# Two of four token norms moved from ScalarE to VectorE, in an interleaved network on one core

**Profiler page.** The page is one execution under the profiler, slowest core; times in us unless marked ns, Lnnn a source line. Parts: engine busy times, 40 slices in busy tenths (PEclk is TensorE's granted clock), DMA queues, the critical chain, the costliest instruction groups (busy, mean ns, idle before and its releaser), DMA issues.

```text
span 2998.7 us, 51624 instructions
## 1 busy us (share of the span) xinstructions
PE 2255.1 (75%) x18248; PEld 1642.6 (55%) x18248; DVE 1662.2 (55%) x4552; ACT 1456.3 (49%) x3110; POOL 947.9 (32%) x1509
## 2 busy tenths in 40 slices
PE   5556467698778876987779877887689779846866
PEld 1045246366656565665656665656566666524734
DVE  6811335366547573757366754757375836574643
ACT  5721112344446453645455544645374446445765
POOL 0000000103632172316331453227231733164253
PEclk9998788899889997999889988999799989857755
DMA  2246747672566436752575356634674267501200
GB/s 110 97 140 139 191 137 181 159 217 98 141 145 185 131 120 136 209 172 73 130 202 164 120 137 155 181 114 134 147 198 157 96 135 200 164 0 32 68 17 17
DMA packets 318363, 401.11 MB, mean 134 GB/s; under 512 B 242254, under 2 KB 283484, under 8 KB 288732
## 3 DMA queue, kind: packets, MB, share of 16 engines
q1 hardware_dynamic: 318108, 397.81, 48.4%
HBM read 322.22 MB, written 75.50 MB: 133 GB/s over the span
## 4 chain that ended last, share of the span: by engine, by line
PE 39%; DVE 17%; DMA 15%; issue 11%; POOL 9%; ACT 5%; SPq 3%; POOLq 0%; DVEq 0%; ACTq 0%
PE bank L917 8%; DMA bands<-arena 6%; DVE arena L1615 5%; PE bank L938 5%; PE bank L1028 3%; DVE arena L1447 3%; DMA arena<-x_in 3%; PE bank L1018 3%; POOL second_ln_scale L804 3%; DMA arena<-scores_hat 2%; POOL arena L821 2%; DVE gn_stats L1489 2%; PE bank L898 2%; PE bank L1007 2%; DMA arena<-bands 2%
## 5 line engine op out<-in xcount | busy, mean ns | idle before, releaser
L917 PE MATMUL bank<-arena 128*98 128x168 f16 x5040 | 452.8, 252 | 88.0 <-issue 71.7
L917 PEld LDWEIGHTS bank<-arena 128*98 128x98 f16 x5040 | 429.5, 135 | 118.6 <-issue 111.3
L938 PE MATMUL bank<-arena 128*32 128x224 f32 (+1 forms) x3264 | 362.6, 490 | 82.2 <-DMA arena<-bands 82.2
L821 POOL CAST arena<-arena 128x512 fp8e5<-128x512 f16 x336 | 280.7, 848 | 423.0 <-DVE arena L1707 422.8
L1335 ACT ACTIVATE arena<-bank 128x512 f16<-128x512 f32 x336 | 195.6, 594 | 277.7 <-DVE arena L1707 151.2
L938 PEld LDWEIGHTS bank<-arena 128*32 128x32 f32 x3264 | 175.5, 128 | 257.4 <-issue 244.2
L1254 ACT ACTIVATE arena<-arena,second_ln_shift,second_ln_scale 128x96 fp8e5<-128x96 f32 (+1 forms) x672 | 257.5, 457 | 30.3 <-POOL second_ln_shift L808 30.1
L1615 DVE SCALAR_TENSOR_TENSOR arena<-arena,taps 96x3136 f32<-96x3136 f32 x72 | 252.4, 3506 | 0.5
L779 POOL TENSOR_TENSOR arena<-arena,inv 112x294 f32<-112x294 f32 x112 | 88.9, 794 | 457.1 <-DVE inv L1568 457.1
L804 POOL TENSOR_TENSOR second_ln_scale<-second_ln_scale,kept 128x4 f32<-128x4 f32 x168 | 204.6, 1218 | 14.0
L803 POOL TENSOR_SCALAR second_ln_scale<-second_ln_mean_var 128x4 f32<-128x4 f32 x168 | 82.1, 489 | 378.0 <-DVE second_ln_mean_var L1640 372.9
(11 more groups left out here) (197 smaller groups left out, 4747.0 us busy)
## 6 DMA issues: line engine op xcount, KB each, us to landing
arena<-bands SPq DMA_DIRECT2D x112, 1344.0 KB, 6.1
arena<-taps_hat SPq DMA_DIRECT2D x80, 1029.0 KB, 5.0
scratch<-arena SPq DMA_DIRECT2D x224, 96.0 KB, 2.3
arena<-x_in SPq DMA_DIRECT2D x16, 1176.0 KB, 13.7
scores_hat<-arena SPq DMA_DIRECT2D x80, 192.9 KB
arena<-dft_x_in SPq DMA_DIRECT2D x56, 196.0 KB, 6.3
arena<-idft_x_in SPq DMA_DIRECT2D x56, 196.0 KB, 5.4
arena<-scratch SPq DMA_DIRECT2D x8, 1344.0 KB, 8.8
```

Source lines behind the costliest of these rows:

```text
L821: eng.tensor_copy(HQ[q % 2][:, m, :], Z16[j % 2], saturate=False).then_inc(up_done, 1)
L917: mm = eng.matmul(bank[0:2 * TAPS, 168 * i:168 * i + 168], WF[n % 2][:, low, i, ky, :], q[g % 2][:, at, :, ky:ky + H], start=(ky == 0 and ...
L938: mm = eng.matmul(bank[32 * h:32 * h + 32, 112 * i:112 * (i + n)], VT[:, PB * u + w - 1, 32 * h:32 * h + 32], BAND[u % 2][:, at:at + (n - ...
```

**Starting point.**

| | before |
|---|---|
| median of 3 runs | 2986.57 us |
| profiled execution, its own time | 3000.67 us |
| its span | 2998.7 us |
| mean granted TensorE clock | 0.87 |
| PE busy | 2255.1 us (75%) |
| PE weight loads busy | 1642.6 us (55%) |
| VectorE (DVE) busy | 1662.2 us (55%), 4552 instructions |
| ScalarE (ACT) busy | 1456.3 us (49%), 3110 instructions |
| GpSimd (POOL) busy | 947.9 us (32%), 1509 instructions |
| norms 1 to 3 applied (L1254, 128x96) | 672 instructions, 257.5 us busy, 457 ns each |
| idle of PE before the fp8 transposes (L1069) until L1254 | 99.6 us, 54 times |
| idle of ACT before L1254 until GpSimd's last step (L808) | 30.1 us, 24 times |

**Computes.**

```python
t = t + fourier(_ln_t(t))                 # norm 0
t = t + _L2_ffn_ref(_ln_t(t), W1, b1, W2, b2)   # norm 1, rounded to fp8
t = t + _L3_attn_ref(_ln_t(t), ...)       # norm 2
t = t + _L3_ffn_ref(_ln_t(t), W1, b1, W2, b2)   # norm 3, rounded to fp8

def _ln_t(v, eps=1e-5):
    m = jnp.mean(v, axis=-1, keepdims=True)
    s = jnp.var(v, axis=-1, keepdims=True)
    return (v - m) / jnp.sqrt(s + eps)

def _qlinear(x, W, b):
    y = q_acc(jnp.einsum('bsk,nk->bsn', q_mul(x), q_mul(W)))
    return q_acc(y + q_mul(b))
# feed-forward: h = relu(_qlinear(x, W1, b1)); y = _qlinear(h, W2, b2)
```

**Patch.** Norms 1 and 3 are applied by VectorE, with `tensor_scalar` on two per-token pointers (multiply by the scale, add the shift), at the place that `apply` has in the order; norms 0 and 2 stay on ScalarE. Three counts of norms applied (norm 0; norms 1 and 3; norm 2) take the place of two (norm 0; norms 1 to 3), and the waits name the one that they need.

```diff
@@ gpsimd, moments
                 if at >= 2:
-                    eng.wait_ge(ln_applied[part], at - 1)
+                    owner, earlier = norm_order[part][at - 2]
+                    if earlier[0] == 0:
+                        eng.wait_ge(first_applied, 7 * owner + earlier[1] + 1)
+                    elif earlier[0] == 2:
+                        eng.wait_ge(gram_applied, 7 * owner + earlier[1] + 1)
+                    else:
+                        eng.wait_ge(quant_applied, 14 * owner + earlier[0] // 2 * 7 + earlier[1] + 1)
@@ tensor, ff_xt
-                eng.wait_ge(ln_applied["second"], norm_at(s, (2 * n + 1, g))[1] + 1)
+                eng.wait_ge(quant_applied, 14 * s + 7 * n + g + 1)
@@ tensor, gram_half
-                eng.wait_ge(ln_applied["second"], norm_at(s, (2, 6 if part else 3))[1] + 1)
+                eng.wait_ge(gram_applied, 7 * s + (6 if part else 3) + 1)
@@ scalar, apply
                 n, g = i
+                if n % 2:
+                    return
...
-                q = 14 * s + n // 2 * 7 + g
-                if n % 2 == 1 and q >= 2:
-                    before = divmod(q - 2, 14)
-                    eng.wait_ge(s_full["a"], rear.past("ff_xt", before[0], divmod(before[1], 7)))
                 eng.wait_ge(ln_moments[part], at + 1)
                 for t in range(4):
                     op = eng.activation(norm_tile(n, s, g)[:, t, 0:96], norm_in(n, g)[:, t, :], ACT.Identity,
-                                        bias=ln_shift[part][:, at % 2, t:t + 1], scale=ln_scale[part][:, at % 2, t:t + 1],
-                                        saturate=False)
-                op.then_inc(ln_applied[part], 1)
+                                        bias=ln_shift[part][:, at % 2, t:t + 1], scale=ln_scale[part][:, at % 2, t:t + 1])
+                op.then_inc(first_applied if n == 0 else gram_applied, 1)
@@ vector
+            def apply(s, i):
+
+                n, g = i
+                if n % 2 == 0:
+                    return
+                part, at = norm_at(s, i)
+                q = 14 * s + n // 2 * 7 + g
+                if q >= 2:
+                    before = divmod(q - 2, 14)
+                    eng.wait_ge(s_full["a"], rear.past("ff_xt", before[0], divmod(before[1], 7)))
+                eng.wait_ge(ln_moments[part], at + 1)
+                for t in range(4):
+                    op = eng.tensor_scalar(norm_tile(n, s, g)[:, t, :], norm_in(n, g)[:, t, :],
+                                           ln_scale[part][:, at % 2, t:t + 1], ln_shift[part][:, at % 2, t:t + 1],
+                                           ALU.mult, ALU.add, saturate=False)
+                op.then_inc(quant_applied, 1)
```

More of the change, by code:

```diff
@@ L591, in hybrid_kernel @@
         xtr_ready = semaphore("xtr_ready")
-        ln_counted, ln_moments, ln_applied = (
-            {s: semaphore(f"{s}_{name}") for s in ("first", "second")} for name in ("counted", "moments", "applied"))
+        ln_counted, ln_moments = (
+            {s: semaphore(f"{s}_{name}") for s in ("first", "second")} for name in ("counted", "moments"))
+        first_applied = semaphore("first_applied")
+        quant_applied = semaphore("quant_applied")
+        gram_applied = semaphore("gram_applied")
         lin_ready = semaphore("lin_ready")
@@ L987, in xt2 @@
                 bank = room(head, f_emptied, "xt2", s, g)
-                eng.wait_ge(ln_applied["first"], 7 * s + g + 1)
+                eng.wait_ge(first_applied, 7 * s + g + 1)
                 for i in range(4):
@@ L1747, in _ @@
                         gn1_mean_out=lambda s, _: gn_mean("gn1", s), gn1_var_out=lambda s, _: gn_variance("gn1", s),
-                        image=image_of, mlp_out=mlp_out, mlp_hidden=mlp_hidden, tap=tap, stats=stats,
+                        image=image_of, mlp_out=mlp_out, mlp_hidden=mlp_hidden, tap=tap, stats=stats, apply=apply,
                         hidden_out=hidden_out, dft_y_out=dft_y_out, linear=linear, relus=relus,
```

**Predicted.** The prediction took no single engine as the bound, with TensorE busy 75% of the span. About 25 us gained against about 23 us lost gave about minus 2 us, so no change: 2983 us, range 2935 to 3035 us.

**Effect.** New time over old: 1.0289, so slower.

The changed kernel takes 3075.15 us (median of 4 runs, 3065.81 to 3082.42) against 2991.21 us before (4 runs, 2982.3 to 3001.46): ratio 1.0289, 95% interval 1.0259 to 1.0319. It is slower by some 86 us. The forecast was 2983 us, no change, in a range that ended at 3035.

The account below looks back on a forecast made before the run.

Parts of the forecast that it names:

- The price of VectorE's time: VectorE's added 73 us, priced by its 17% of the chain over 55% busy, was to cost about 23 us.
- The size of the added time: On VectorE, 112 moved groups at 0.65 us each, taken from the nearest statistics row (0.74 us), were to add about 73 us.
- The gain on ScalarE: Shorter norms on the path (about 14 us) and 171 us off ScalarE (17 us), partly overlapping, were to save about 25 us.
- price of a tenth: ScalarE's 5% of the chain over 49% busy prices its 171 us of relief at a tenth, 17 us.
- The 0.9 us by which a norm was to get shorter: Each norm on the path shortens by about 0.9 us; two such groups in each of 8 samples give about 14 us.
- The stretch of the taps: Where the depthwise taps run on VectorE, a moved norm was to start some 2.8 us later.
- a late GpSimd would hold VectorE: In the tap stretch, a late GpSimd was now also to hold VectorE, in order; no separate size given.
- The rival that the prediction named: Three or four tap-stretch norms per sample each push the order 1.5 to 2 us: about 3035 us; slower by over 1%: 0.30.

**Why the prediction was wrong.**

The main cause: the added work in VectorE's fixed order delays the PSUM evictions and other work behind it, TensorE waits longer for these, and its clock falls more often. With the norms left on ScalarE and only the same VectorE instructions added, for nobody, the kernel already lost 74 us (ratio 1.0246 of the 1.0289 that the change has; 3067.05 us against 3001.8, 65 us between the medians), in the profiled execution half of it as more idle time of TensorE (31.5 us) and half as more busy time for the same matmuls (31.4 us). TensorE's time at the lower clock, 777 us before, was 872 us there and 912 us in the change.

- **The price of VectorE's time. This is the step that failed.** The prediction priced an added microsecond at VectorE's share of the chain over its busy share, 17% over 55%, or 0.31. The added work alone cost 74 us for 105.5 us of busy time, 0.70 a microsecond. With statistics instructions in its place, for 99.8 us of busy time, it cost 41 us, 0.41 a microsecond (0.31 to 0.51), so a part of the 0.70 seems to go with the kind of instruction and was in no term of the sum. A share of the chain tells what is on the path now; it does not tell what comes onto it when every eviction behind the new work moves by 1 us. In one stretch of each sample, from the second group norm's statistics to the first tap of the depthwise convolution, 1.03 us of norm made TensorE wait 1.74 us and not 0.78, its granted clock over 12 us fell from 1.00 to 0.72, and the stretch grew from 37.9 to 44.8 us on average. That is half of the 13.9 us that a sample lost. Most of it goes with the clock: with about half of the norm's time at that place (0.46 us) the wait was 1.17 or 1.18 us in every sample, and the stretch took 39.1 us in three samples where the clock held and 44.0 us in two where it fell.
- **The size of the added time.** Forecast 0.65 us a group and 73 us in all, by the nearest statistics row; it was 1.04 us a group (median; 1.12 on average) and 98 us. The group's four instructions have two pointers and an fp8 output, and take 343 ns each on average where the statistics take 243. This alone would have added 8 us at the forecast price, and adds some 18 us at 0.70.
- **The gain on ScalarE.** Its price of a tenth was about right: with 89.4 us taken off ScalarE and nothing put on VectorE the kernel gained 11 us (3 to 19), 0.12 a microsecond, the shorter norm included. At 151 us of relief that is some 19 us, where 25 were forecast. The 0.9 us by which a norm was to get shorter was 0.5 us (1.53 to 1.04).
- **The stretch of the taps.** It was named as the place of the strongest loss, by a norm that starts some 2.8 us later. It does: TensorE's longest wait for a norm there grew from 4.0 to 7.1 us in each middle sample. But the nine taps took 49.7 us instead of 48.7, so little of it stayed. The expectation that a late GpSimd would hold VectorE came to 3.2 us in all. The loss was outside: 6.9 us a sample in the stretch ahead of the taps, where TensorE had been busy at full clock, and 5.8 us behind them, where the time at the lower clock grew by 15.1 us and the idle time by 1.0 us.
- **Waiting for VectorE's turn.** TensorE's idle time before the fp8 transposes grew by 71 us (99.6 to 170.9), nearly the size of the loss, and was not its main cause. With only this dependency added, and next to no work, that idle time grew by 21 us and the kernel lost 16 us (ratio 1.0054), for which the prediction's sum had no term. With only the work added it did not grow at all and the kernel lost 74 us. The view of waits puts idle time down to what ended it, and TensorE's idle time in all grew by only 44.5 us: part of the 71 us had been waits for something else.
- **The direction.** The rival that the prediction named, slower at 3035 us, had the right sign and too little of it, for another reason than the one it gave. (The terms of the sum, 25 us gained and 23 lost from 2986.57, give 2985 us where 2983 was forecast; nothing hangs on these 2 us.)

What stays open: the work alone (74 us), the dependency alone (16 us) and the relief of ScalarE (19 us) come to 71 us where the change costs 86; the interval of the first is 21 us wide to either side, so this does not show a further cause. Nor is the price of a microsecond one number: in the change with one wide instruction a group, VectorE was 44.3 us busier and the kernel lost 41 us, which with the same relief and dependency comes to 1.0 a microsecond. Of the 74 us, 33 (18 between the medians) were missing with statistics instructions of nearly the same total time; whether that is blocking between `tensor_scalar` and GpSimd was not isolated. Where the loss of norm 3 (48 us with this norm alone on VectorE) falls was not traced to single waits. No run holds the clock fixed, so how much of the slower clock is an effect of these waits and how much comes by chance is not separated.

**What to carry to other kernels.**

In an order fixed by a list, an engine with 45% idle time is not free: look at what stands right behind the slot that gets the new work, and at which other engine waits for that. An eviction on which TensorE waits already (0.78 us here) is the warning sign: 0.46 us of added work made the wait 0.40 us longer and 1.03 us made it 0.96 us longer, and the clock may come down as well. Work added at a slot, read and written by nobody, measures the price of the load without the rest of the change.

**What the hardware showed that was not expected.**

- A wait of TensorE of 1.74 us in an otherwise busy stretch was mostly followed by the lower clock. In the three kernels with 1.03 or 1.04 us of added VectorE time there, the granted clock over the 12 us from the aggregate on was below 1.00 (0.66 to 0.86) in 17 of 18 samples (2 to 7 of each). With a wait of 1.18 us it was so in 3 of 6, with waits of 0.78 to 0.80 us (four kernels) in 1 of 24.
- Four `tensor_scalar` of 128x96 from f32 to fp8 with two pointers took 1.04 us in the median (1.12 on average), one of 128x384 0.47 us (0.535 on average); the same on ScalarE took 1.53 us and 0.700 us.
- Nearly the same VectorE time cost 74 us as `tensor_scalar` (105.5 us busy) and 41 us as statistics (99.8 us busy), 65 and 47 us between the medians.
